# Fourier tower: inverse row transform with its table stationary, turned out of PSUM by VectorE

## The edit

The inverse row transform swaps its operands: the table (40 rows by 128 columns) is stationary, and 320 columns of modes move. A step is two such matmuls, one on partitions 0 to 39, one on 64 to 103, into the two banks of a PSUM pair, and there are 16 steps a layer (8 in an oct) instead of 32. VectorE alone empties a step, with one transpose of 128x1024 in 32x32 blocks straight into Z. Each oct has a Z of its own (`ZS`; the first lies where Y was). V moves from quads to pairs, and its DMAs bring the first half pair under a semaphore of its own (`v_first`). The finish works by sets of 16 rows: one step takes one image of each of the two pairs of the set, `channels` fills two pairs of banks at a time, and the row transforms of the second oct are put between the finish steps of the first. Some weight buffers and the last stage of spectral weights move to other memory, and their waits move with them.

```diff
@@ -49,24 +49,22 @@
...
     h6 = over_h.reshape(2, HW, 2, 2, MODES, 2)
-    back_h = np.zeros((128, 2, HW))
-    rows = back_h[:2 * KR].reshape(2, 4, 2, 5, 2, HW)
+    back_h = np.zeros((128, 2, 2, 4, 8))
     back_w = np.zeros((128, 2, HW))
...
         h6[i, :, 1, 0, :, i], h6[i, :, 1, 1, :, i] = sin, cos
-        rows[0, :, i, :, i], rows[1, :, i, :, i] = cos.T.reshape(4, 5, HW), -sin.T.reshape(4, 5, HW)
+        rows = back_h[64 * i:64 * i + KR].reshape(4, 2, 5, 2, 2, 4, 8)
+        c6, s6 = (a.T.reshape(4, 5, 4, 2, 8).transpose(0, 1, 3, 2, 4) for a in (cos, sin))
+        rows[:, 0, :, :, 0], rows[:, 1, :, :, 0] = c6, -s6
+        rows[:, 0, :, :, 1], rows[:, 1, :, :, 1] = s6, c6
         back_w[64 * i:64 * i + MODES, i], back_w[64 * i + 32:64 * i + 32 + MODES, i] = (twice * cos.T)[W_MODES], (-twice * sin.T)[W_MODES]
...
             over_w[i, :, odd, 0, :, i // 2, i % 2], over_w[i, :, odd, 1, :, i // 2, i % 2] = cos[:32, odd::2], -sin[:32, odd::2]
-    real = back_h.reshape(128, 128)
-    imag = np.zeros((128, 128))
-    imag[:KR], imag[KR:2 * KR] = -real[KR:2 * KR], real[:KR]
-    crossed = lambda a: np.concatenate([a[:, HW:], a[:, :HW]], axis=1)
     return {"t_over_w": over_w.reshape(128, J * KR), "t_over_h": over_h.reshape(128, 4 * KR),
-            "t_back_h": np.concatenate([real, imag, crossed(real), crossed(imag)], axis=1),
+            "t_back_h": back_h.reshape(128, 128),
             "t_back_w": back_w.reshape(128, 128),
...
@@ -111,19 +109,18 @@
...
-        VR = 128
-        VROWS = 2 * MODES * CH + 32
         Y = modes[:, 0:CH // 2 * KR * G]
-        V = [Y[:, VROWS * qd:VROWS * qd + VROWS] for qd in range(QUADS)]
+        VW = MODES * CH
+        V = [T[0][:, VW * g:VW * g + VW] for g in range(5)] + [Y[:, 8192 + VW * g:8192 + VW * g + VW] for g in range(3)]
+        ZS = [Y[:, 0:8192], Z]
...
         stage = take(SW)
-        stage_last = Y[:, 6656:6656 + SW]
         SF = 5 * MODES * CH
...
-        W = [take(8 * 128) for a in range(5)] + [Y[:, a * 1024:(a + 1) * 1024] for a in range(5)]
+        W = [take(8 * 128) for a in range(5)] + [T[1][:, a * 1024:(a + 1) * 1024] for a in range(4)] + [T[0][:, 2560:3584]]
...
@@ -192,13 +189,13 @@
...
-        Y_RING, F2_RING, S_RING, Z_RING = (4, 5, 6, 7), (0, 1, 2, 3), (4, 5, 6, 7), (2, 3)
-        OUT_PAIRS = (0, 4, 6)
+        Y_RING, F2_RING, S_RING, Z_PAIRS = (6, 7, 4, 5), (0, 1, 2, 3), (4, 5, 6, 7), (6, 4)
+        OUT_PAIRS = (0, 2, 4)
         HID_RING, EX_RING, TP_BANKS = (0, 1, 2, 4), (3, 5, 6), ((0, 7), (6, 0), (6, 0))
...
         WARM = (3, 1, 11, 3, 1, 4, 1, 1)
-        FC1_PAIRS, FC2_BANK = (4, 6, 0), 2
+        FC1_PAIRS, FC2_BANK = (6, 2, 4), 0
...
@@ -273,7 +270,7 @@
...
             dst = W[n % 10].rearrange("p (m q f) -> p m q f", m=8, q=4)[:, :, 0:Q]
-            src = (stage, stage, stage_last)[tt][:, a * 256:(a + 1) * 256].rearrange("p (m o f) -> p m o f", m=8, o=1)
+            src = stage[:, a * 256:(a + 1) * 256].rearrange("p (m o f) -> p m o f", m=8, o=1)
             if by_act:
...
@@ -287,19 +284,23 @@
...
-        def z_step(n):
-            qd, k = divmod(n, 8)
-            dst = Z[0:VR, :].rearrange("p (h r o) -> p h r o", h=HW, r=J)[:, :, qd % 2::2]
-            return dst[:, :, :, 4 * k:4 * k + 4], bank(Z_RING[n % 2])[0:VR, :].rearrange("p (o r h) -> p h r o", o=4, r=2)
-        def load_v(eng, qd, i):
-            for kr in range(2):
-                p0 = 8 * kr + 4 * (qd // 2) + 2 * i + qd % 2
-                src = S[p0:p0 + 113:16, :].rearrange("p (a f) -> p a f", a=5)
-                c0 = i * MODES * CH
-                eng.dma_start(V[qd][KR * kr:KR * kr + KR, c0:c0 + MODES * CH], src).then_inc(v_loaded[qd], 16)
+        def z_pair(n):
+            return Z_PAIRS[n % 2 if n < 8 else 0]
+        def z_turn(n):
+            g, oh = divmod(n, 2)
+            j0 = 4 * (g // 2 % 2) + g % 2
+            dst = ZS[g // 4].rearrange("p (h j o e) -> p j o h e", h=16, j=8, e=2)
+            return dst[:, j0:j0 + 3:2, 16 * oh:16 * oh + 16], ps[:, z_pair(n):z_pair(n) + 2, :]
+        def load_v(eng, g, c0=0, c1=VW, loaded=None):
+            for kk in range(2):
+                p0 = 8 * kk + g
+                src = S[p0:p0 + 113:16, :].rearrange("p (a f) -> p a f", a=5)[:, :, c0:c1]
+                eng.dma_start(V[g][64 * kk:64 * kk + KR, c0:c1], src).then_inc(loaded or v_loaded[g], 16)
@@ -713,8 +714,8 @@
...
                 pool.wait_ge(staged[1], l * 16 + 16)
+                pool.wait_ge(y_ps, l * 32 + 32)
                 for n in (5, 6, 8, 9):
-                    pool.wait_ge(f2_ps, l * 12 + (9 if n < 7 else 10))
                     spread(n)
...
@@ -746,17 +748,18 @@
...
                 sp.dma_start(cwb, t["cwb"][l]).then_inc(layer_w, 16)
-                sp.wait_ge(f2_ps, l * 12 + 12)
-                sp.dma_start(stage_last[0:64, :], t["sw"][l, 256:320]).then_inc(staged[2], 16)
+                sp.wait_ge(w_spread, l * 13 + 9)
+                sp.wait_ge(a_spread, l * 6 + 4)
+                sp.dma_start(stage[0:64, :], t["sw"][l, 256:320]).then_inc(staged[2], 16)
                 sp.wait_ge(s_sb, l * 15 + 15)
-                load_v(sp, 0, 0)
-                for qd in range(1, QUADS):
-                    for i in range(2):
-                        load_v(sp, qd, i)
+                load_v(sp, 0, 0, VW // 2, v_first)
+                load_v(sp, 0, VW // 2, VW)
+                for g in range(2, PAIRS):
+                    load_v(sp, g)
...
                 if l + 1 < LAYERS:
-                    sp.wait_ge(a_spread, l * 6 + 4)
+                    sp.wait_ge(a_spread, l * 6 + 6)
                     sp.dma_start(stage, t["sw"][l + 1, 0:128]).then_inc(staged[0], 16)
...
@@ -893,50 +897,47 @@
...
-                def back_over_h(qd, steps=range(8)):
-                    pe.wait_ge(v_loaded[qd], 64 * (l + 1))
-                    for k in steps:
-                        n = 8 * qd + k
-                        if n >= 2:
-                            pe.wait_ge(z_act if n % 2 else z_dve, l * 16 + n // 2)
-                        for c in range(4):
-                            for part in range(4):
-                                c0 = part // 2 * MODES * CH + (4 * k + c) * MODES
-                                m = mm(bank(Z_RING[n % 2])[32 * part:32 * part + 32, 128 * c:128 * c + 128],
-                                       V[qd][:, c0:c0 + 32], back_h[:, 128 * part:128 * part + 128], start=True, stop=True)
-                        m.then_inc(z_ps, 1)
-                def channels(n):
-                    for i in range(2):
+                def back_over_h(n):
+                    g, oh = divmod(n, 2)
+                    if n == 0:
+                        pe.wait_ge(v_first, 32 * (l + 1))
+                    else:
+                        pe.wait_ge(v_loaded[g], 32 * (l + 1))
+                    if n >= 2:
+                        pe.wait_ge(z_dve, l * 16 + (n - 1 if n <= 8 else n))
+                    for kk in range(2):
+                        rows = slice(64 * kk, 64 * kk + KR)
+                        o = bank(z_pair(n) + (kk ^ g // 2 % 2)).rearrange("p (o m) -> p o m", o=16)[:, :, 0:MODES]
+                        m = mm(o, back_h[rows, :], V[g][rows, VW // 2 * oh:VW // 2 * oh + VW // 2], start=True, stop=True)
+                    m.then_inc(z_ps, 1)
+                def channels(m):
+                    if m:
+                        pe.wait_ge(x_ready, l * 32 + 24 + 4 * m - 2)
+                    for g in range(2):
+                        for i in range(2):
+                            for a in range(2):
+                                rows, cols = (slice(64 * b, 64 * b + 64) for b in (a, a ^ i))
+                                ins = mm(bank8(OUT_PAIRS[(2 * m + i) % 3] + g)[cols], cw[rows, rows],
+                                         xcols(2 * m + g, i)[rows], start=True, stop=False)
+                    ins.then_inc(c_ps, 1)
+                def finish(n):
+                    o, k, i = n // 8, n // 2 % 4, n % 2
+                    pe.wait_ge(z_dve, l * 16 + 8 * o + 4 * i + 4)
+                    pe.wait_ge(c_ps, l * 8 + n // 2 + 1)
+                    for h in range(8):
                         for a in range(2):
-                            rows, cols = (slice(64 * b, 64 * b + 64) for b in (a, a ^ i))
-                            m = mm(bank8(OUT_PAIRS[n % 3] + i)[cols], cw[rows, rows], xcols(n, i)[rows],
-                                   start=True, stop=False)
-                    m.then_inc(c_ps, 1)
-                def finish(o):
-                    pe.wait_ge(z_dve, l * 16 + 8 * (o + 1))
-                    pe.wait_ge(z_act, l * 16 + 8 * (o + 1))
-                    for k in range(8):
-                        n = 8 * o + k
-                        if 2 <= k < 7:
-                            pe.wait_ge(x_ready, l * 32 + 24 + 2 * n - 2)
-                            channels(n + 1)
-                        pe.wait_ge(c_ps, l * 16 + n + 1)
-                        for h in range(8):
```

(87 more changed lines are left out.)

## The program it belongs to

```python
def _spectral_conv(x, w):                       # x: B, 32, 64, 64; M1 = M2 = 20
    x_ft = jnp.fft.rfft2(x, norm='ortho')
    out = jnp.einsum('bixy,ioxy->boxy', x_ft[:, :, :M1, :M2], w.astype(x_ft.dtype))
    out_ft = jnp.zeros((B, w.shape[1], H, W // 2 + 1), dtype=x_ft.dtype)
    out_ft = out_ft.at[:, :, :M1, :M2].set(out)
    return jnp.fft.irfft2(out_ft, s=(H, W), norm='ortho')

x = coords @ fc0_w + fc0_b
x = jnp.transpose(x, (0, 3, 1, 2))
for sw, cw, cb in ((sw0, cw0, cb0), (sw1, cw1, cb1), (sw2, cw2, cb2), (sw3, cw3, cb3)):
    x1 = _spectral_conv(x, sw)
    x2 = jnp.einsum('bchw,oc->bohw', x, cw) + cb[None, :, None, None]
    x = _gelu(x1 + x2)
...
x = _gelu(x @ fc1_w + fc1_b)
return (x @ fc2_w + fc2_b)[..., 0]
```

## The kernel as it stood

| what | value |
| --- | --- |
| time, median of three runs | 635.55 us |
| profiled execution, its own time | 636.73 us |
| its span on the slowest core | 634.8 us |
| spans of the eight cores | 625.2 to 634.8 us |
| mean granted TensorE clock, by core | 0.949 to 0.972 |
| TensorE busy | 560.6 us (88%) |
| VectorE busy | 255.9 us (40%) |
| ScalarE busy | 261.5 us (41%) |
| GpSimd busy | 202.8 us (32%) |
| chain that ended last | TensorE 72%, VectorE 13%, issue 6%, DMA 5%, ScalarE 3% |
| one gelu of 128x1024 (L1060) | 1114 ns, 64 of them |
| one fold of GpSimd, 128x1024 (L268) | 2409 ns, 42 of them |

### Its profile

How to read it: one execution, slowest core, us unless ns; L and a number is a source line. 1 busy time by engine, 2 the same in 40 slices (tenths; PEclk the granted TensorE clock), 3 DMA queues, 4 the chain that set the end, 5 groups by cost and what they waited for, 6 DMA issues and landing times.

```text
span 634.8 us, 29021 instructions; the slowest of 8 cores (625.2 to 634.8 us)
## 1 busy us (share of the span) xinstructions
PE 560.6 (88%) x13805; PEld 427.8 (67%) x13805; DVE 255.9 (40%) x417; ACT 261.5 (41%) x390; POOL 202.8 (32%) x117
## 2 busy tenths in 40 slices
PE   7499988999998789999889989996899999977994
PEld 3388766777896767789867778995777732333573
DVE  0354463126746211575711155572203000177448
ACT  2044523444731134475113537610243577652432
POOL 0500061484707147471705655251000000043001
PEclk9599999999999799999979999997899999987977
DMA  5110013100001410000041000003300000000000
GB/s 123 28 44 3 4 41 129 45 4 4 9 4 32 138 45 5 4 9 4 23 138 55 4 4 9 4 24 90 140 6 4 4 1 2 1 0 0 0 1 17
DMA packets 8302, 19.11 MB, mean 30 GB/s; under 512 B 2168, under 2 KB 3576, under 8 KB 8056
## 3 DMA queue, kind: packets, MB, share of 16 engines
q1 hardware_dynamic: 6416, 16.30, 8.4%
q10 hardware_dynamic: 1704, 0.96, 0.7%
q0 software_dynamic: 64, 0.00, 0.1%
HBM read 10.43 MB, written 0.26 MB: 17 GB/s over the span
## 4 chain that ended last, share of the span: by engine, by line
PE 72%; DVE 13%; issue 6%; DMA 5%; ACT 3%; ACTq 0%; SPq 0%; DVEq 0%
PE ps L907 21%; PE ps L937 9%; PE ps L867 8%; PE ps L916 8%; PE ps L841 7%; PE ps L990 5%; PE ps L893 3%; DMA modes<-fc_b 3%; PE ps L976 3%; DMA modes<-modes 2%; ACT arena L1060 2%; DVE arena L1087 2%; DVE arena L1102 2%; PE ps L797 1%; PE ps L805 1%
## 5 line engine op out<-in xcount | busy, mean ns | idle before, releaser
L907 PE MATMUL ps<-arena,modes 128*32 128x128 f32 x4096 | 132.4, 288 | 12.9 <-DMA modes<-modes 9.1
L907 PEld LDWEIGHTS ps<-arena,modes 128*32 128x32 f32 x4096 | 118.2, 116 | 31.8 <-issue 11.8
L268 POOL TENSOR_TENSOR modes<-arena 128x1024 f32<-128x1024 f32 x42 | 99.8, 2409 | 72.4 <-DVE arena L1102 37.2
L1158 DVE COPY arena<-ps 128x512 f32<-128x512 f32 x64 | 44.3, 692 | 178.9 <-PE ps L907 111.5
L937 PEld LDWEIGHTS ps<-arena 64*64 64x64 f32 x4096 | 75.4, 135 | 33.5 <-issue 33.2
L1060 ACT ACTIVATE arena<-ps,arena 128x1024 f32<-128x1024 f32 x64 | 70.3, 1114 | 56.5 <-PE ps L937 56.4
L1055 ACT ACTIVATE arena<-ps 128x512 f32<-128x512 f32 x64 | 38.2, 597 | 133.2 <-PE ps L907 133.2
L937 PE MATMUL ps<-arena 64*64 64x64 f32 x4096 | 75.9, 219 | 9.8 <-issue 9.4
L1030 ACT ACTIVATE modes<-ps 128x320 f32<-128x320 f32 x128 | 61.1, 480 | 41.2 <-PE ps L841 33.3
L841 PE MATMUL ps<-arena 128*64 128x80 f32 x2048 | 73.3, 233 | 4.1 <-DVE arena L1102 2.3
L841 PEld LDWEIGHTS ps<-arena 128*64 128x64 f32 x2048 | 71.8, 138 | 5.8 <-DVE arena L1102 2.8
(11 more groups left out here) (139 smaller groups left out, 488.3 us busy)
## 6 DMA issues: line engine op xcount, KB each, us to landing
modes<-modes SPq DMA_DIRECT2D x56, 100.0 KB
arena<-sw SPq DMA_DIRECT2D x8, 640.0 KB, 5.4
arena<-tail_w SPq DMA_DIRECT2D x1, 1804.5 KB, 10.7
modes<-sw SPq DMA_DIRECT2D x4, 320.0 KB, 4.0
modes<-x SPq DMA_DIRECT2D x4, 256.0 KB
modes<-modes ACTq DMA_DIRECT2D x8, 100.0 KB
arena<-cwb SPq DMA_DIRECT2D x4, 64.5 KB, 1.9
arena<-t_back_h SPq DMA_DIRECT2D x1, 256.0 KB, 3.9
```

What stands on the lines that cost most here:

```text
L268: ops.tensor_tensor(halves[e % 6].rearrange("p (h w) -> p h w", w=32), src[:, 0], src[:, 1], ALU.subtract if odd else ALU.add).then_inc(do ...
L907: m = mm(bank(Z_RING[n % 2])[32 * part:32 * part + 32, 128 * c:128 * c + 128], V[qd][:, c0:c0 + 32], back_h[:, 128 * part:128 * part + 128 ...
L1158: nc.vector.tensor_copy(dst, src).then_inc(z_dve, 1)
```

## Timing with the edit

Run time went down by 5.8%.

| what | before | after |
| --- | --- | --- |
| time, median | 635.62 us | 597.46 us (596.47 to 602.41, 4 runs) |
| ratio to before | | 0.9425, 95% interval 0.9364 to 0.9486 |
| span of the slowest core | 634.8 us (core 3) | 596.2 us (core 7) |
| mean granted clock, by core | 0.949 to 0.972 | 0.907 to 0.930 |
| TensorE busy | 560.6 us | 510.7 us |

The changed kernel is 38 us faster. Its median lies just inside the forecast range of 562 to 598 us, and the ratio, which puts it at 635.6 x 0.9425 = 599 us, just above it. In some executions the cores of one die are granted a lower clock and the time is some per cent longer; comparisons leave these out. These are the costliest groups of the page after (busy, mean ns of one | idle before, releaser), and they answer to the earlier trace rows and to the transposes of the earlier trace rows.

A forecast was written before the change was run, and what follows sets the result against it. The prediction took TensorE to bound the changed stretch, with VectorE and ScalarE idling on its matmuls. From 635.5 us it took 67 for the row transforms and added 8 given back: 577 us, 8 in 10 between 562 and 598.

The forecast's parts named there:

- The new step costs 0.65 us, so the row transforms save 67 us: Inverse row transform: 16 steps of 0.65 us replace 32 of 1.03 us a layer, saving 67 us over four layers.
- The two row groups overlap: Inverse row transform: both matmuls of a step run side by side; if not, 5 us more a layer, 597 us.
- The first eight steps of a layer: Inverse row transform: these run at the pace of VectorE's 1.22 us transposes, 10.6 us a layer with the start.
- The eight later steps hide behind the finish: Row transforms between finish steps: transposes hide behind finish and channel products, so TensorE pays 8 x 0.65 = 5.2 us a layer.
- About 8 us given back: All four layers: about 2 us a layer lost again, through TensorE's lower clock and less time for the folds.
- Half clock: First eight row transforms: TensorE, no longer full, may stay at 1.2 GHz longer; part of the 8 us given back.
- the forecast's way to a slower kernel: Finish: half clock throughout adds up to 36 us a layer; half of that gives about 649 us; slower kernel 0.03.
- Less time for the folds: Between first oct and next forward transform: 14 GpSimd folds have less time; no size of its own.

## Looking back

### Why the prediction had the direction and the mechanism, and missed the size

The forecast was 577 us, 58.6 us faster; the measured change is 38 us (597.5 us, ratio 0.9425).

**Main cause of the measured outcome.** With the table stationary, two float32 matmuls of 320 moving columns, side by side on two row groups of the array, do what 32 matmuls of 128 columns did. TensorE's busy time for the inverse row transform fell from 132.4 to 69.5 us, and the time the steps take, waits for the transposes included, from 132.4 to 73.7 us, 59 us less. Spreading the mixing weights earlier gave 7 us more: with the late spreading put back alone, the kernel took 605.4 us. The shorter way from the mixing to the first row transform gave 5 us in the ledger of the two traces; that part was not tried by itself. In the finish 36 us were given back on the slowest core, 29 us on the mean of the eight.

**The new step costs 0.65 us, so the row transforms save 67 us: right in mechanism, close in size.** They saved 59 us. The two row groups overlap, as assumed: a step held TensorE for 0.74 us at full clock, a little over the 0.65 us, and for 1.37 us at half clock. The first eight steps of a layer went at VectorE's pace, 10.4 to 11.2 us against 10.6 forecast, and the transpose took 1.25 us against 1.22. The eight later steps took 7.5 us a layer instead of 5.2.

**The eight later steps hide behind the finish: right, and worth more than thought.** The forecast put the second half of a layer's row transforms between the finish steps. With those steps taken out of the finish and put together, on their single PSUM pair, the kernel took 661.1 us, 64 us more, and TensorE's wait for their transposes rose from 2.6 to 40.2 us.

**About 8 us given back: this step failed. It was 36 us on the slowest core, 29 us on the mean of the eight.** The sum took the finish and the channel products as unchanged work and asked only for a slower clock. Three things were in it.

- *Order.* The finish now works by sets of 16 rows, that is two finish steps and their channel products. The change issues the channel products of a set in one group, right ahead of the finish that needs them, and that group waits for the gelu of the step before the last. Two finish steps took 4.60 us in the second oct instead of 3.69 us, a closed chain of products, finish, gelu, products; three sets in each of four layers make that 11 us. The forecast priced the pieces and did not lay the new order out against the three PSUM pairs. Moving only the products of the last three sets one step earlier, on a fourth pair, took 17 us out of this stretch on the mean of the eight cores, 5 us of it by shorter gaps of the kind named last below; giving the kernel before the new order alone made it 6 to 7 us slower (ratio 1.0098).
- *Half clock.* The forecast had 8 us for it and for the folds together. The thin row transforms left TensorE at 0.50 for up to 20 us a layer. With TensorE kept busy there, the finish stretches of the three cores at full clock took 177.7 us against 192.3 us on the mean of the changed kernel: 15 us, of which 12 us are outside the row transforms. As a way to a faster kernel it brought nothing, since the added work cost the same again. That the clock stays low through the whole finish, the forecast's way to a slower kernel, did not happen: the stretches were granted 0.87 to 0.98.
- *Gaps inside the finish that the profile calls issue*: 16.1 us against 9.4 us before on the slowest cores, but 14.1 us against 12.2 us on the mean of the eight, so about 2 us. Each gap of more than 0.5 us ends 1.0 to 1.6 us after a packet of the DMA queue that the profile calls instruction, which speaks for a wait for instructions; no run was made on them.

These shares overlap, because slower matmuls also lengthen the chain. The 11 us of the closed chain, 12 us of half clock and 2 us of gaps come near the 29 us of the mean, not to an exact sum.

**Less time for the folds: named, but not priced, and it sets the next bound.** The folds are the sums and differences of halves of x from which the next layer's transform starts. In the changed kernel the shorter time costs little (TensorE waits 2.0 us for the turned folds, 2.3 us before). With the fourth PSUM pair, row transforms and finish took 17 us less in four layers, but that wait rose to 10.4 us and the forward transforms took 12 us longer; the time fell by only 2.4 us, within the noise.

**Not foreseen:** the mixing shrank from 35.7 to 29.0 us in four layers, the way to the first row transform from 28.3 to 23.4 us. They made up for a part of the miss: 8 us too little saved and 28 us too much given back, against 12 us here and 4 us in the rest of the span, leave the 20 us between forecast and median.

### What to carry to other kernels

When a change regroups work, draw the chain of buffers for the new order before adding up engine time: which PSUM pair does each group need, whose eviction frees it, and is the consumer the very next instruction. Work taken off a bound engine can lower its clock and so slow the work that follows. And before tuning the stretch that became visible, look at what starts when it ends: here the next layer's folds took back 12 of 17 us.

### What the runs showed of the hardware

- Matmuls of 64x64 on two quarters of the array instead of four cost twice as much: 0.48 us against 0.24 us for each float32 matmul of 512 columns. The Trainium skill, TensorE: Matmul & The Clock Gate, Part 3, says that small matmuls on different tiles of the array run concurrently; the runs agree.
- A VectorE add of two SBUF operands (128x1024) takes 1.21 us while GpSimd is idle, and up to 6.03 us in the run with the fourth PSUM pair, where GpSimd folds the whole time. Each of the five slow ones on that core ended 1.1 us after the end of a GpSimd fold, and two of the GpSimd folds beside them took 3.38 us instead of 2.4. The Trainium skill, SBUF — State Buffer, "SBUF: two separate sides", says that the port pair shared by the two engines is an exclusive lock for a whole instruction, which a VectorE operation with two SBUF inputs needs too. The trace agrees with that.
- In the eight row transforms of a layer TensorE was 10.1 of 11.2 us busy in its records and stayed at 0.50; in the denser stretches before the change it was back at full clock after about 6 us.
- TensorE's gaps called issue in the stretches of small matmuls, of 0.5 to 4.8 us, all end 1.0 to 1.6 us after one packet of the DMA queue called instruction has ended (178 of 178, both kernels, eight cores).
